# Second cross chunk of the first attention: three tile pairs for the DMA queue and one tile for TensorE

### What is the reference?

```python
att = jnp.einsum('bhqd,bhkd->bhqk', q, k) * scale
att = jnp.where(causal[None, None], att, -jnp.inf)
y = jnp.einsum('bhqk,bhkd->bhqd', jax.nn.softmax(att, axis=-1), v)
attc = jnp.einsum('bhqd,bhkd->bhqk', qc, kc) * scale
y = y + jnp.einsum('bhqk,bhkd->bhqd', jax.nn.softmax(attc, axis=-1), vc)
```

### What was edited?

In the second chunk of each cross unit of the first attention, the pairs are tiles (2, 3), (5, 6) and (8, 9) in place of (2, 3) and (6, 7), and TensorE sums tile 11 in place of tiles 10 and 13. The second argument of pairs is used in that call for those 8 chunks alone. The second attention gets two pairs there as before, and so keeps its tiles 10 and 13.

```diff
@@ attention @@
                     joined = () if seg.causal else pairs if ahead else pairs_last
-                    direct_sums = PE_SUMS_CAUSAL if seg.causal else PE_SUMS if ahead else PE_SUMS_LAST
+                    direct_sums = PE_SUMS_CAUSAL if seg.causal else PE_SUMS if len(joined) == 3 else PE_SUMS_LAST
                     adder = "pe" if m in direct_sums and len(kts) > 4 and cut == 0 else "dve"
@@ two_layers @@
-            attention(nc, "att0", const, scr, [(seg, n) for k, n in enumerate(order) for seg in (segments[k % 2], segments[2])], [segments[0], segments[2]], 2, 5, ((2, 3), (7, 8), (12, 13)), ((2, 3), (6, 7)))
+            attention(nc, "att0", const, scr, [(seg, n) for k, n in enumerate(order) for seg in (segments[k % 2], segments[2])], [segments[0], segments[2]], 2, 5, ((2, 3), (7, 8), (12, 13)), ((2, 3), (5, 6), (8, 9)))
```

### What did one profiled run look like?

The page is one execution under the profiler, slowest core; times in us unless marked ns, Lnnn a source line. Parts: engine busy times, 40 slices in busy tenths (PEclk is TensorE's granted clock), DMA queues, the critical chain, the costliest instruction groups (busy, mean ns, idle before and its releaser), DMA issues. The chain is left out here.

```text
span 2253.3 us, 49703 instructions
## 1 busy us (share of the span) xinstructions
PE 2052.2 (91%) x21372; PEld 864.7 (38%) x21372; DVE 1551.1 (69%) x1902; ACT 1398.1 (62%) x1661; POOL 321.5 (14%) x342
## 2 busy tenths in 40 slices
PE   6997899799999999999769899999889999999976
PEld 3443444243434434333334444444323333333322
DVE  4555644388898898998845333332259999999967
ACT  3222322499999999899633212122088999999925
POOL 2323222100000000000012020201032000000003
PEclk9999999899999999999979999999999999999988
DMA  5565436445675674584253101030076777778631
GB/s 167 198 202 200 145 115 191 126 88 115 129 164 114 127 167 110 120 178 105 53 155 113 56 20 56 19 81 19 19 166 147 170 164 169 159 168 173 161 122 75
DMA packets 170842, 283.02 MB, mean 126 GB/s; under 512 B 19114, under 2 KB 121970, under 8 KB 158451
## 3 DMA queue, kind: packets, MB, share of 16 engines
q1 hardware_dynamic: 158082, 188.50, 29.5%
q0 software_dynamic: 12528, 91.23, 20.2%
HBM read 116.89 MB, written 71.50 MB: 84 GB/s over the span
## 5 line engine op out<-in xcount | busy, mean ns | idle before, releaser
L1057 ACT ACTIVATE att_pt<-att_sc 128x1024 f32<-128x1024 f32 (+1 forms) x1216 | 1094.1, 1058 | 41.9 <-PE att_sc L975 14.3
L1097 DVE TENSOR_TENSOR att_acc<-att_acc,att_pt 128x1024 f32<-128x1024 f32 (+2 forms) x752 | 827.9, 1159 | 106.3 <-ACT att_pt L1057 77.6
L971 PE MATMUL att_sc<-keys_ctx_q,keys_ctx_k 97*32 97x512 f16 x8192 | 564.8, 382 | 32.3 <-PEq L378 17.8
L989 PE MATMUL att_po<-att_pt,keys_ctx_v 128*32 128x512 f32 x4096 | 531.3, 594 | 0.0
L971 PEld LDWEIGHTS att_sc<-keys_ctx_q,keys_ctx_k 97*32 97x32 f16 x8192 | 198.4, 96 | 507.5 <-issue 254.8
L1069 POOL DMA_DIRECT2D att_pt<-att_pt x87 | 75.1, 863 | 1050.9 <-PE att_po L989 1050.9
L989 PEld LDWEIGHTS att_po<-att_pt,keys_ctx_v 128*32 128x32 f32 x4096 | 121.7, 110 | 109.3 <-issue 13.4
L1097 DVE TENSOR_TENSOR att_acc<-att_pt 128x1024 f32<-128x1024 f32 (+1 forms) x96 | 109.7, 1183 | 28.5 <-ACT att_pt L1057 25.2
L1615 DVE TENSOR_TENSOR ffn_htl<-ffn_h,ffn_hth 128x512 f16<-128x512 f32 x64 | 48.6, 767 | 97.8 <-POOL ffn_hth L1545 97.8
L971 PE MATMUL att_sc<-keys_own_q,keys_own_k 97*32 97x512 f16 (+3 forms) x1536 | 100.0, 327 | 2.4 <-issue 2.2
L1620 DVE SCALAR_TENSOR_TENSOR ffn_tmp<-ffn_main,ffn_b 128x512 f32<-128x512 f32 x16 | 11.1, 692 | 128.7 <-PE ffn_main L164 128.7
(11 more groups left out here) (255 smaller groups left out, 2629.8 us busy)
## 6 DMA issues: line engine op xcount, KB each, us to landing
att_pt<-att_pt POOLq DMA_DIRECT2D x87, 1024.0 KB, 8.2
VC<-ctx_v SPq DMA_DIRECT2D x16, 1024.0 KB, 4.2
keys_ctx_v<-VC SPq DMA_DIRECT2D x16, 1024.0 KB, 8.9
keys_ctx_k<-KH SPq DMA_DIRECT2D x32, 384.0 KB, 10.3
KH<-ctx_kh SPq DMA_DIRECT2D x16, 512.0 KB, 3.0
KL<-ctx_kl SPq DMA_DIRECT2D x16, 512.0 KB, 4.0
keys_ctx_q<-QH SPq DMA_DIRECT2D x64, 128.0 KB, 10.3
keys_ctx_k<-KL SPq DMA_DIRECT2D x16, 384.0 KB, 9.6
```

What stands on the lines that cost most here:

```text
L971: mm = pe.matmul(sc[keys, 2 * (u % SLOTS) + h, cut:CH], seg.k[0:SK, kt // TT, head, kt % TT * P + band * D:kt % TT * P + (band + 1) * D], ...
L989: mm = pe.matmul(po[part, cut:CH], seg.v[:, kt, part], exps(i)[:, h, cut:CH], start=first, stop=last, skip_group_check=True)
L1057: act.activation(exps(i)[:, 2 * pair:2 * pair + 2, cut:CH], sc[:, 2 * (u % SLOTS):2 * (u % SLOTS) + 2, cut:CH], ACT.Exp, scale=EXP_SCALE). ...
L1097: dve.tensor_tensor(a[:, heads, cut:CH], other[:, heads, cut:CH], p[:, heads, cut:CH], ALU.add).then_inc(add_done, 1)
```

### How fast was the old version?

| | us |
|---|---|
| time, median of 3 runs (lowest, highest) | 2256.18 (2256.13, 2257.64) |
| time of the profiled execution | 2254.97 |
| its span | 2253.3 |
| PE busy | 2052.2 (91%) |
| DVE busy | 1551.1 (69%) |
| ACT busy | 1398.1 (62%) |
| POOL busy | 321.5 (14%) |

### Faster or slower?

The edit cost 0.96% of the run time.

| | us |
|---|---|
| kernel after, median of 4 runs (lowest, highest) | 2279.22 (2276.64, 2281.62) |
| kernel before, median of 4 runs (lowest, highest) | 2256.91 (2256.13, 2259.90) |
| ratio after / before, 95% interval | 1.0096 (1.0079 to 1.0114) |
| span of the profiled execution, before and after | 2253.3 and 2277.0 |

A forecast was written before the change was run, and what follows sets the result against it. ScalarE was taken to pace the second cross chunk's first half and TensorE the later half, with VectorE's late adds now delaying TensorE's sum: 2.1 us times 8 is 17 us, less 2 us for gaps, giving 2271 us, range 2254 to 2278.

The forecast's parts named there:

- VectorE idles some 3.6 us before the transpose and ends at 673.0 instead of 668.3: Second cross chunk: VectorE idle from about 648.6 to near 652.3, then eight tiles at 2.3 us plus 2.35 us of other work.
- TensorE's saved 0.86 us a chunk: Second cross chunk: one tile less for TensorE to sum, two halves of 0.43 us, at most 6.9 us over 8 chunks.
- a wait of some 3 us: TensorE would reach the second cross chunk's sum at 670.0 and wait there for VectorE, done at about 673.0.
- The sum stands 2.1 us later in each unit: At the second cross chunk's sum TensorE stands 2.1 us later than before; times 8 that is 17 us.
- less 2 us for gaps of TensorE in the own unit that may swallow some: Own unit: 2 us taken off the 17 us because TensorE's gaps there may swallow some of the delay.
- The rival, that VectorE still ends in time: Second cross chunk: VectorE's late adds end before TensorE asks, saved sums count whole, 2249.3 us; faster by over 0.2%: chance 0.13.

### Why the kernel became slower, and what the prediction got wrong

**The main cause.** A chunk of a cross unit is a row of 16 tiles of keys, whose sum the softmax needs. VectorE adds tiles, the DMA queue adds the first tile of a pair onto the second, TensorE sums single tiles itself, and it sums VectorE's total over the partitions when it is already two steps into the own unit that follows. In the second cross chunk of each of eight units the new pairs take tiles 8 and 9 from VectorE at a time when it has nothing else to do, and leave it with as many as before in all (11). It idles 3.58 us ahead of the transpose of the preceding chunk's denominators, and has eight tiles to add behind it instead of six, the last of them the third pair in the first step of the own unit. VectorE reaches the own unit 4.3 us later. TensorE needs its sum there and waits 1.4 to 2.4 us for it in each unit, 16.4 us in all, so that the sum stands 1.75 us late; ScalarE, which waited for nothing of VectorE's before, waits 1.61 us for a buffer, and TensorE goes 1.17 us slower behind the sum. A unit takes 86.85 us instead of 84.78, and the first attention 705.8 instead of 686.6. With all but 32 columns a head of the third pair's add taken away, TensorE's wait was at most 0.48 us and the first attention took 690.3 us. With the two old pairs and one tile less on TensorE VectorE had 12 tiles to add, one more, and that attention took 689.9 us: not how much it adds counts but when it can. The Trainium skill, page "PSUM — Partial Sum Buffer", section "Engine vs sequencer instructions", says that VectorE's queue is strictly first in, first out. By that rule an instruction ready behind the waiting transpose can't pass it; the trace agrees, but this held back little here: the first half of tile 10, next behind the transpose, was ready 0.48 us before the transpose started. The first 3.1 of the 3.58 us were idle because there was no tile to add.

**Point by point.**

- *VectorE idles some 3.6 us before the transpose and ends at 673.0 instead of 668.3.* Right: 3.58 us, and 20.25 us from the transpose to the own unit where 20.7 were forecast and 15.52 measured before.
- *TensorE's saved 0.86 us a chunk is lost in a wait of some 3 us.* Right in kind: it waits 1.39 to 2.43 us. With the saving given to VectorE as one more tile and no further pair the kernel came to 1.0008 of before (0.9996 to 1.0020), so the saving brought nothing there.
- *The sum stands 2.1 us later in each unit, times 8 is 17 us, less 2 us for gaps of TensorE in the own unit that may swallow some.* This is the step that failed. The sum stood 1.75 us late, less than forecast. But what follows it was put at a gain, and it was a loss: ScalarE waited 1.61 us for a buffer that VectorE freed late, then 2.40 us for TensorE, and TensorE took 4.66 us to its next sum instead of 3.49. Where the kernel before ran undisturbed a unit lost 2.9 us, not 2.1. The mean distance between units came out 2.07 us longer, close to the forecast 2.1, by luck: the kernel before had four pauses of TensorE of 0.75 to 1.26 us, in which it waited for nothing shown, and the changed one had none that long.
- *The ends of the row of units*, which the forecast left out. The first attention is 19.1 us longer, where 15 were forecast. From the last changed chunk's sum to its end it takes 3.4 us more: 1.4 us to the next sum, 1.1 us to the last one, where TensorE waits 3.77 us for VectorE instead of 2.67, and 0.9 us behind that, mainly because this last sum took 1.93 us at a granted clock of 0.50, after the wait, where it had taken 1.07 us at 1.00.
- *The forecast of 2271 us and its upper bound of 2278.* The median was 2279.22 us. Beyond the 4 us that the forecast lacks in the first attention, the two spans differ by 4.6 us outside the first attention, where the programs are the same and runs differ by as much; the range left no room for that on top of a forecast on the small side.
- *The rival, that VectorE still ends in time* (2249.3 us). It didn't in any unit: TensorE waited for it at all eight sums.
- The queue, which the prediction left out, was rightly left out: with the third transfer cut to 32 columns of one head the first attention took 705.8 us, as in the changed kernel.

With three pairs and TensorE's two tiles kept, VectorE had 10 tiles to add and TensorE didn't wait for it at any of the eight sums, but the kernel was still 1.0035 (1.0020 to 1.0050) of before. In its trace two of the seven distances between units hold pauses of TensorE of 1.83 and 2.60 us in which it waited for nothing shown. What makes them isn't settled.

### What carries over to other kernels?

Taking work from an engine helps only if what is taken lies in a stretch where that engine is behind: list what it can do between two points at which it must wait for others, before and after, and not the totals. Here two tiles left the stretch ahead of a wait, which VectorE had filled up to 1 us, and two came to the stretch behind it, where it had 2.6 us to spare before TensorE asked and got 4.6 us more to do. Then follow the delay past the first wait: here the same late adds also held the buffers that ScalarE needed, and that cost 1.17 us a unit beside the 1.75 us at the sum. And when a loss repeats over equal units, look at the first and the last of them apart, and compare single units, not only the mean.

### What did the runs show of the hardware?

- The landing time of other loads went up with the queue's accumulating transfers: the megabyte loads of the values landed in a median of 8.9 and 7.8 us in the two kernels with 87 transfers of 1024 KB, in 9.8 to 11.3 us in the three with 95, and in 6.7 us with 87 and eight small ones. The first attention took 705.8 us at 11.3 us and at 6.7 us.
- The stretches from the own unit's copy to the next unit's tile 4 were even in the changed kernel, 24.61 to 24.88 us, where they took 25.97 to 27.79 us before. The longer ones before hold the pauses marked "issue". The two of 24.88 us in the changed kernel are those in which the granted clock was 0.66 for the 5 us around the sum (766 to 771 and 940 to 945 us), behind a wait of TensorE of 2.42 and 1.77 us; behind waits of 2.42 us in two other units it stayed at 1.00.
- Stretches whose instructions don't differ between the kernels varied by up to 6 us from trace to trace (1133.3 to 1139.5 us behind the first attention), a quarter of the difference that was to be explained.
